# A bias term of the cross-attention scores, from one product for all heads instead of eight

## The chip, the cores and the metric

The kernel runs on the 8 cores of one Trainium2 chip, all with the same program. Each core has five engines with their own instruction streams: TensorE (PE; its weight loads are shown as PEld), VectorE (DVE), ScalarE (ACT), GpSimd (POOL) and SyncE (SP, which here only issues transfers). They wait for each other through semaphores. The metric is the device time of the slowest core in microseconds (us). Times that follow are medians of several runs; the profile is of one further execution, on its slowest core, core 7.

## What is computed

One decoder layer on 4 batches of 256 rows with 128 channels: a causal self-attention with 16 heads, a cross-attention with 16 heads of 64 channels over 1601 context rows, and a gated feed-forward block. The part that matters here is the scores of the cross-attention:

```python
q = (query @ Wq + bq).reshape(b, sq, N_HEAD, KEY_DIM)
k = (key @ Wk + bk).reshape(b, key.shape[1], N_HEAD, KEY_DIM)
scores = jnp.einsum('bqhd,bkhd->bhqk', q, k) / TEMP
attn = jax.nn.softmax(scores, axis=-1)
```

Here `query` is the layer-normed result of the self-attention. The bias `bk` adds to every score of one query and one head the same number, q . bk, for that head. The kernel scores the raw context against a folded query (q times Wk, per head), and then needs q . bk for each of its 128 rows and each of 16 heads. It enters the bias column that ScalarE adds inside the exponential.

## The kernel before

Each core takes 128 query rows. All the loads are issued by SP at the start in one order (lines 238 to 261): x, the mask, the self-attention's weights, `w_wq`, the context, `w_po`, the three small bias tables (`bq_c`, `bk_c`, `bv_c`: 128 partitions by 8 head pairs), `w_wk`, `w_wo`, `w_wv`, then the context once more in rows (`keys_raw`, two transfers), then three rows of 128 numbers that are each read once for every partition (`bo_row`, `gamma_all`, `beta_all`), then the integer weights of the feed-forward block.

The order of work is written out by hand. Self-attention comes first. It ends in a sum of eight products in PSUM bank 3 (`project_self`, L474, which also holds the residual), which releases `ys_mm`. From there VectorE takes mean and variance (L860, L863, L866), GpSimd makes the inverse root (L280), VectorE writes `xn1` (L967), TensorE turns it (L592) and VectorE copies it to `xt1` (L982). Meanwhile TensorE folds weights (L495, L359) as far as it can before it must wait for `xn1`; the rest of the folding stands behind L592. ScalarE rounds the context rows (L709), which wait for `keys_raw`.

From `xt1` come the first folded query (L597; rounded at L761 by ScalarE; its remainder at L989 by VectorE, in `query_rest`), the queries of the first eight heads (`cross_q`, L506), the scores of head 0 (L535, L536, L539), and then `bk_share(0, 4)` (L522): for each head pair, one product of the queries `q_c` with a table `bk_heads` of two columns. GpSimd makes this table from `bk_c` with two copies (L320, L321); they release `bk_done`. VectorE copies the eight sums out of PSUM twice, once scaled (`copy_share`, L999, L1000), before it forms the exponential's bias (L1021, L1023). `bk_share(4, 8)` for the other eight heads follows in the loop over heads at u = 1, into bank `ps_z`, between two steps of that loop, and has its own `copy_share(1, ...)` on VectorE. The weighted sum that reuses that bank, and the ninth head's bias, wait for it (`t_done` at 2).

The loop over 16 heads then runs: scores of the next head (`scores`), transposes of this head's probabilities (`turn`, L548), and, one head pair behind, their product with the context rows (`weigh`, L558). ScalarE takes the exponentials (L785) and rounds the transposed probabilities (L796); VectorE takes row maxima (L1004) and the remainders (L1032). Every f32 product of TensorE stands in the profile as two matmuls.

Of the kernel before, what the change touches and what calls it, by code (L numbers as in the profile page):

```python
# [5 lines left out]
ALU = mybir.AluOpType  # L6
# [11 lines left out]
P = 128  # L18


def decoder_layer(nc, x, mask, ctx_t, ctx_k, pq, pk, pv, po, wq, bq_t, wk_t, bk_t, wv_t, bv_t, wo, bo, gamma, beta,
# [27 lines left out]
    with ExitStack() as ctx:  # L49
        def sb(name, shape, dt=F32):  # L50
            return ctx.enter_context(nc.sbuf_tensor(name, shape, dt))
# [4 lines left out]
        def sem(name):  # L56
            return ctx.enter_context(nc.semaphore(name))
# [21 lines left out]
        head_win = sb("head_win", [P, P + H])  # L79
        bk_heads, bq_heads = sb("bk_heads", [P, NP, 2]), sb("bq_heads", [P, 2])  # L80

# [3 lines left out]
        w_vo = sb("w_vo", [P, H, D])  # L85
        gate_w, up_w = sb("gate_w", [P, HID]), sb("up_w", [P, HID])
        down_w = sb("down_w", [P, HT, D])
        ctx_hi, ctx_lo = sb("ctx_hi", [P, SKP], F32R), sb("ctx_lo", [P, SKP], F32R)
# [49 lines left out]
        ident_done, identb_done = sem("ident_done"), sem("identb_done")  # L138
        blank_done = sem("blank_done")
        ones_done, pad_done, bk_done, bv_done = sem("ones_done"), sem("pad_done"), sem("bk_done"), sem("bv_done")  # L140
        ctxhi_done, ctx_split, keyshi_done, keys_split = (sem(n) for n in ("ctxhi_done", "ctx_split", "keyshi_done",
# [92 lines left out]
        def _(sp):  # L234
# [17 lines left out]
            load(wo_got, w_wo[:, :, :], wo.rearrange("(c p) d -> p c d", p=P))  # L252
            load(wv_got, w_wv[:, :, :], wv_t)
            load(keys_got, keys_raw[:, 0:FT, :], ctx_k[0:FT * P].rearrange("(i p) d -> p i d", p=P))
            load(keys_got, keys_raw[0:KL, FT, :], ctx_k[FT * P:SK])
# [12 lines left out]
        def _(pool):  # L268
# [29 lines left out]
            pool.wait_ge(ones_done, 1)  # L298
            then(pool.memset(bk_heads[:, :, :], 0.0))
            then(pool.memset(bq_heads[:, :], 0.0))  # L300
# [16 lines left out]
            for a in range(2):  # L317
                rows = slice(a * DK, (a + 1) * DK)
                then(pool.tensor_copy(bq_heads[rows, a:a + 1], bq_c[rows, 0:1]))
            then(pool.tensor_copy(bk_heads[0:DK, :, 0], bk_c[0:DK, :]))  # L320
            pool.tensor_copy(bk_heads[DK:P, :, 1], bk_c[DK:P, :]).then_inc(bk_done, 1)  # L321
            pool.wait_ge(bk_done, 1)

            inverse_root(2)

            then(pool.memset(ones[:, :], 1.0))
            pool.wait_ge(wo_got, 16)
# [16 lines left out]


            pool.wait_ge(ffn_got, 48)
            for k, (scaled, whole) in enumerate(((gate_w[:, :], gate_int[:, :]), (up_w[:, :], up_int[:, :]),
# [5 lines left out]
        def _(pe):  # L353
# [164 lines left out]

            def bk_share(first, last, bank):

                for p in range(first, last):
                    mm = pe.matmul(bank[:, 2 * (p - first):2 * (p - first) + 2], q_c[:, p, :], bk_heads[:, p, :],  # L522
                                   start=True, stop=True)
                mm.then_inc(t_mm, 1)

# [35 lines left out]
            def weigh(j, first, last):  # L561

                if first == 0 < last:
                    pe.wait_ge(ptlo_done, TG * (2 * j + 2) - 1)
                    if j == 0:
                        pe.wait_ge(qflo_done, 5)
                        pe.wait_ge(t_done, 2)
# [37 lines left out]
            pe.wait_ge(qflo_done, 1)  # L605
            bk_share(0, 4, ps_t[0][:, :])
            pe.wait_ge(vo_cp, 4)
# [5 lines left out]
            for u in range(H):  # L613
# [7 lines left out]
                if u + 1 < H:  # L621
# [25 lines left out]
                    if u == 1:  # L647
                        fold_queries(5)
# [196 lines left out]
        def _(dve):  # L845
# [86 lines left out]
            def weigh_values(g, weighed):  # L932
# [60 lines left out]

            def copy_share(k, first, last, bank):

                dve.wait_ge(t_mm, k + 1)
                heads = slice(2 * first, 2 * last)
                share = bank[:, 0:2 * (last - first)]
                dve.tensor_copy(t_bk[:, heads], share)  # L999
                dve.tensor_scalar(t_bk8[:, heads], share, TEMP, None, ALU.mult).then_inc(t_done, 1)  # L1000

# [7 lines left out]
            def exp_bias(u):  # L1009
# [3 lines left out]
                dve.wait_ge(dve_step, third)  # L1013
                if u == 8:
                    dve.wait_ge(t_done, 2)
                three = mark(first_maxima(u))
                if u == 0:
                    copy_share(0, 0, 4, ps_t[0][:, :])
                    dve.wait_ge(t_done, 1)
# [23 lines left out]
            def add_head(j, a):  # L1043
# [19 lines left out]
            for u in range(H):  # L1063
# [15 lines left out]
                if u == 0:  # L1079
                    query_rest(4)  # L1080
                if u == 1:
                    copy_share(1, 4, NP, ps_z)
                if u == 2:
# [121 lines left out]
```

## Time and profile before

| | |
|---|---|
| median of 3 runs | 154.93 us (154.88 to 155.06) |
| the profiled execution: its own time | 155.3 us |
| the profiled execution: span of its slowest core, core 7 | 153.7 us |
| spans of the eight cores | 152.2 to 153.7 us |
| TensorE busy, share of the span | 94% |
| VectorE, ScalarE, GpSimd busy | 68%, 61%, 15% |

The span runs from the first to the last instruction of a core; some 1.6 us of the time lie around it. A busy share is the time in which an engine had work, over the whole span. In the rows "idle" is the time in which the engine had nothing just before the instruction, and behind the arrow stands what ended it. Transfers all finish in the first 36 us.

### The profile page before, as it was taken

What the parts mean: (1) busy time and instruction counts of PE and PEld (TensorE: products, weight loads), DVE (VectorE), ACT (ScalarE), POOL (GpSimd) and SP (SyncE); (2) the same over time, 40 slices, a digit from 0 to 9 for tenths busy, and PEclk for the clock granted to TensorE, in tenths of its full rate; (3) what the DMA queues carried; (4) which work ended last, traced back from release to release, by engine and by line L of the source; (5) the groups of instructions that cost most, each with busy time, mean ns of one, the idle gap of its engine ahead of it and who ended that gap; (6) DMA issues with size and microseconds to landing.
All of it is one profiled execution on the core that took longest, in us unless ns stands there. A gap on an engine that the chain in (4) does not pass through costs nothing.

```text
span 153.7 us, 3651 instructions; the slowest of 8 cores (152.2 to 153.7 us)
## 1 busy us (share of the span) xinstructions
PE 144.1 (94%) x1058; PEld 128.3 (84%) x1058; DVE 105.1 (68%) x303; ACT 94.1 (61%) x268; POOL 23.1 (15%) x36
## 2 busy tenths in 40 slices
PE   6499996999989999999999999999999999999883
PEld 6497874899777899999999989999999999999452
DVE  0506696437888698786887877878778687554632
ACT  0041898187876965957768578495585866845050
POOL 2413365188850000000000000000000000000000
PEclk9959999999999999999999999999999999999999
DMA  4799986570000000000000000000000000000000
GB/s 65 162 354 296 278 214 193 82 166 0 0 0 6 0 0 0 4 2 0 0 6 0 0 0 4 0 0 6 2 0 0 0 4 0 0 4 2 0 0 17
DMA packets 7136, 7.18 MB, mean 47 GB/s; under 512 B 781, under 2 KB 5966, under 8 KB 7118
## 3 DMA queue, kind: packets, MB, share of 16 engines
q1 hardware_dynamic: 7118, 6.96, 17.3%
q8 instruction: 9, 0.15, 0.4%
q14 instruction: 9, 0.07, 0.2%
HBM read 6.89 MB, written 0.07 MB: 45 GB/s over the span
## 4 chain that ended last, share of the span: by engine, by line
PE 85%; DVE 4%; issue 3%; ACT 3%; DMA 2%; POOL 1%; DVEq 0%; POOLq 0%; ACTq 0%
PE ps_zy L558 21%; PE ps_t L548 15%; PE ps_s L535 9%; PE ps_s L539 8%; PE ps_s L536 8%; PE ps_s L372 3%; PE ps_s L558 3%; ACT w_vo L735 3%; PE ps_s L402 2%; PE ps_zy L583 2%; DMA x_in<-in_x 2%; PE ps_t L394 2%; PE ps_zy L515 1%; PE ps_s L474 1%; POOL rstd L280 1%
## 5 line engine op out<-in xcount | busy, mean ns | idle before, releaser
L796 ACT ACTIVATE pt_hi<-ps_t 128x512 fp32r<-128x512 f32 x64 | 32.5, 516 | 29.3 <-PE ps_t L548 29.0
L1004 DVE TENSOR_REDUCE mx<-ps_s 128x1 f32<-128x288 f32 (+1 forms) x64 | 35.2, 570 | 14.1 <-PE ps_s L539 14.1
L1032 DVE TENSOR_TENSOR pt_lo<-ps_t,pt_hi 128x512 fp32r<-128x512 f32 x64 | 36.1, 581 | 3.6 <-ACT pt_hi L796 3.6
L785 ACT ACTIVATE probs<-ps_s,ebias 128x512 f32<-128x512 f32 (+1 forms) x64 | 37.5, 595 | 0.4 <-DVE ebias L1023 0.2
L548 PE MATMUL ps_t<-ident,probs 128*128 128x128 f32 (+1 forms) x208 | 32.5, 273 | 0.8 <-DVE pt_lo L1032 0.7
L548 PEld LDWEIGHTS ps_t<-ident,probs 128*128 128x128 f32 (+1 forms) x208 | 25.1, 140 | 4.2 <-issue 2.0
L558 PE MATMUL ps_zy<-pt_hi,keys_hi 128*128 128x256 f32 (+1 forms) x91 | 26.9, 296 | 0.0
L558 PE MATMUL ps_zy<-pt_hi,keys_lo 128*128 128x256 f32 (+1 forms) x91 | 25.7, 283 | 0.0
L558 PE MATMUL ps_zy<-pt_lo,keys_hi 128*128 128x256 f32 (+1 forms) x91 | 25.7, 283 | 0.0
L535 PE MATMUL ps_s<-ctx_hi,qf_hi 128*128 128x288 f32 (+1 forms) x64 | 25.4, 397 | 0.1
L539 PE MATMUL ps_s<-ctx_hi,qf_lo 128*128 128x288 f32 (+1 forms) x64 | 22.1, 345 | 0.0
L536 PE MATMUL ps_s<-ctx_lo,qf_hi 128*128 128x288 f32 (+1 forms) x64 | 22.0, 344 | 0.0
L558 PEld LDWEIGHTS ps_zy<-pt_lo,keys_hi 128*128 128x128 f32 (+1 forms) x91 | 17.3, 190 | 0.6
L558 PEld LDWEIGHTS ps_zy<-pt_hi,keys_hi 128*128 128x128 f32 (+1 forms) x91 | 17.1, 188 | 0.6
L558 PEld LDWEIGHTS ps_zy<-pt_hi,keys_lo 128*128 128x128 f32 (+1 forms) x91 | 17.2, 189 | 0.0
L535 PEld LDWEIGHTS ps_s<-ctx_hi,qf_hi 128*128 128x128 f32 x64 | 12.1, 188 | 1.7 <-issue 0.5
L539 PEld LDWEIGHTS ps_s<-ctx_hi,qf_lo 128*128 128x128 f32 x64 | 12.0, 188 | 1.4
L785 ACT ACTIVATION_READ_ACCUMULATOR probs<-ps_s,ebias 128x1 f32 x64 | 13.1, 205 | 0.0
L536 PEld LDWEIGHTS ps_s<-ctx_lo,qf_hi 128*128 128x128 f32 x64 | 12.2, 190 | 0.1
L735 ACT ACTIVATE w_vo<-w_vo,nmx 128x256 f32<-128x256 f32 x16 | 7.9, 497 | 1.0 <-DVE nmx L904 1.0
L378 PE MATMUL ps_t<-fill 128*128 128x128 bf16 x55 | 5.6, 285 | 1.5 <-DVE fill L883 1.5
L894 DVE COPY probs<-ps_s 128x512 f32<-128x512 f32 x4 | 2.8, 692 | 5.7 <-PE ps_s L402 5.7
(174 smaller groups left out, 193.1 us busy)
## 6 DMA issues: line engine op xcount, KB each, us to landing
ctx_raw<-in_ctx_t SPq DMA_DIRECT2D x1, 800.5 KB, 11.7
keys_raw<-in_ctx_k SPq DMA_DIRECT2D x1, 768.0 KB
w_pq<-in_pq SPq DMA_DIRECT2D x2, 256.0 KB, 6.8
w_pk<-in_pk SPq DMA_DIRECT2D x2, 256.0 KB, 6.9
w_pv<-in_pv SPq DMA_DIRECT2D x1, 512.0 KB, 8.4
w_wq<-in_wq SPq DMA_DIRECT2D x1, 512.0 KB, 9.8
w_po<-in_po SPq DMA_DIRECT2D x1, 512.0 KB, 12.4
w_wk<-in_wk_t SPq DMA_DIRECT2D x1, 512.0 KB, 7.4
```

The costliest lines, as they stand in the source:

```text
L372: pe.matmul(bank, ident_b[:, :], blank[:, :], start=True, stop=True)
L378: pe.matmul(ps_t[1][:, 0:P], fill[:, :], fill[:, :], start=True, stop=True)
L535: pe.matmul(dst, qf_hi[:, u, :], ctx_hi[:, keys], start=True, stop=False)
L536: pe.matmul(dst, qf_hi[:, u, :], ctx_lo[:, keys], start=False, stop=False)
L539: pe.matmul(dst, qf_lo[:, u, :], ctx_hi[:, keys], start=False, stop=True).then_inc(s_mm, 1)
L548: mm = pe.transpose(ps_t[g % 2][0:n, (i % 4) * P:(i % 4 + 1) * P], probs[:, u % 2, i * P:i * P + n], ident[:, :])
L558: return pe.matmul(z, c[0:n, i, :], pt[0:n, j % 2, i, :, :].rearrange("p a n -> p (a n)"), start=first, stop=last)
L735: act.activation(turned_sign, turned_sign, ACT.Exp, bias=nmx[:, 4 * g + i:4 * g + i + 1], scale=-1.0, accum_out=sums_s[:, 4 * g + i:4 * g ...
L785: act.activation(probs[:, u % 2, CUTS[c]:CUTS[c + 1]], ps_s[:, c, 0:w], ACT.Exp, bias=ebias[:, u:u + 1], scale=TEMP, accum_out=sums[:, u, ...
L796: act.activation(hi, src, ACT.Copy).then_inc(pthi_done, 1)
L1004: return dve.tensor_reduce(mx[:, u, c:c + 1], ps_s[:, c, 0:chunk_width(c)], AX.X, ALU.max)
L1032: dve.tensor_tensor(lo, src, hi.bitcast(F32), ALU.subtract).then_inc(ptlo_done, 1)
```

## The change

The products `q_c` times `bk_heads` go. Since q = x Wq + bq, the wanted number is x . (Wq bk) + bq . bk, per head. SP loads `bk` whole, 1024 numbers, into each of the 128 partitions (512 KB written, as a row that is read once for every partition), between `w_wv` and `keys_raw`. VectorE multiplies it by `w_wq`, 1024 elements per partition, and later sums each head's 64 elements into `wq_bk` (128 x 16). TensorE multiplies `xt1` by `wq_bk` and adds, through a matrix of ones, the products bq * bk that GpSimd now writes into `b_prod` in place of the copies. So all 16 heads come at once, where the first eight came before. The new row lies in the space of the feed-forward weights, which GpSimd writes much later.

```diff
+            load(bkall_got, ffn_w[:, 0:HV], bk_t.rearrange("r c -> (r c)").partition_broadcast(P))
             load(keys_got, keys_raw[:, 0:FT, :], ...)
...
-            then(pool.tensor_copy(bk_heads[0:DK, :, 0], bk_c[0:DK, :]))
-            pool.tensor_copy(bk_heads[DK:P, :, 1], bk_c[DK:P, :]).then_inc(bk_done, 1)
+            then(pool.tensor_tensor(b_prod[0:DK, :, 0], bk_c[0:DK, :], bq_c[0:DK, :], ALU.mult))
+            then(pool.tensor_tensor(b_prod[DK:P, :, 1], bk_c[DK:P, :], bq_c[DK:P, :], ALU.mult))
+            pool.memset(ones[:, :], 1.0).then_inc(bk_done, 1)
             pool.wait_ge(bk_done, 1)
             inverse_root(2)
-            then(pool.memset(ones[:, :], 1.0))
...
+            pool.wait_ge(wqbk_done, 1)
             pool.wait_ge(ffn_got, 48)
...
-            def bk_share(first, last, bank):
-                for p in range(first, last):
-                    mm = pe.matmul(bank[:, 2 * (p - first):2 * (p - first) + 2], q_c[:, p, :], bk_heads[:, p, :], ...)
+            def bk_share(bank):
+                pe.wait_ge(wqbk_done, 1)
+                pe.matmul(bank[:, 0:H], xt1[:, :], wq_bk[:, :, :].rearrange("p c a -> p (c a)"), start=True, stop=False)
+                pe.matmul(bank[:, 0:H], ones[:, :], b_prod[:, :, :].rearrange("p c a -> p (c a)"), start=False,
+                          stop=True).then_inc(t_mm, 1)
...
             (loop over heads, u == 1)
-                        bk_share(4, NP, ps_z)
...
             (VectorE, behind the copy of the last quarter of o_self_t, L960)
+            dve.wait_ge(wq_got, 16)
+            dve.wait_ge(bkall_got, 16)
+            turned_wq = w_wq[:, :].rearrange("p (c r) -> p r c", r=P)
+            bk_times_wq = mark(dve.tensor_tensor(bk_all, bk_all, turned_wq, ALU.mult))
             dve.wait_ge(ys_mm, 1)
             moments([ps_s[:, 3, 0:P]])
...
             (VectorE, behind the copy to xt1, ahead of query_rest(0))
+            dve.wait_ge(dve_step, bk_times_wq)
+            dve.tensor_reduce(wq_bk[:, :, :], bk_all.rearrange("p (a r) c -> p c a r", a=2), AX.X,
+                              ALU.add).then_inc(wqbk_done, 1)
             query_rest(0)
...
             (VectorE, loop over heads, u == 1)
-                    copy_share(1, 4, NP, ps_z)
```

The waits for `t_done` at 2 (TensorE's at the first weighted sum, VectorE's at head 8) go as well. `copy_share` now copies 16 columns instead of 8, once. In the product `w_wq` is read with a step of 128 elements (512 bytes), because `bk`'s row is laid out with the head pair innermost; the sum reads with a step of 8 elements (32 bytes).

## Rows read from the trace of the kernel before

**Rows 1.** The page, its chain of work that ended last, share by engine.
```profile
PE 85%; DVE 4%; issue 3%; ACT 3%; DMA 2%; POOL 1%; DVEq 0%; POOLq 0%; ACTq 0%
```
**Rows 2.** The chain in order of time: start us, us, what.
```profile
27.16 1.37 PE ps_s L474 x12
...
31.93 0.64 PE ps_t L597 x4
```
**Rows 3.** VectorE's timeline: start us, us, line, what, [idle before <- releaser].
```profile
27.26 0.42 DVE L960 COPY q_c<-ps_zy 128x256 f32<-128x256 f32 x1 [0.78 <-PE ps_zy L464]
28.62 0.30 DVE L860 BATCH_NORM_STATS2 stats<-ps_s 128x6 f32<-128x128 f32 x1 [0.94 <-PE ps_s L474]
...
31.17 0.29 DVE L982 COPY xt<-ps_t 128x128 f32<-128x128 f32 x1 [0.55 <-PE ps_t L592]
32.93 0.61 DVE L989 SCALAR_TENSOR_TENSOR qf_lo<-ps_t,kq_bias,qf_hi 128x128 fp32r<-128x128 f32 x2 [1.47 <-ACT qf_hi L761]
```
**Rows 4.** Groups of instructions: count | busy us, mean ns | idle before.
```profile
L1004 DVE TENSOR_REDUCE mx<-ps_s 128x1 f32<-128x512 f32 x10 | 6.9, 690 | 2.8 <-PE ps_s L539 2.8
L936 DVE TENSOR_TENSOR o_self<-ps_t,w_diag 128x256 f32<-128x256 f32 x4 | 1.6, 422 | 0.2
...
L328 POOL TENSOR_TENSOR bv_wo<-w_wo,bv_c 128x1024 f32<-128x1024 f32 x1 | 1.9, 1896 | 0.2 <-POOL ones L326 0.2
```
**Rows 5.** SP's timeline of issues.
```profile
14.29 0.43 SPq L236 DMA_DIRECT2D w_wo<-in_wo  x1
14.76 2.44 SPq L236 DMA_DIRECT2D w_wv<-in_wv_t  x1
```
**Rows 6.** Transfers: count, KB, us from issue to landing.
```profile
w_wo<-in_wo SPq DMA_DIRECT2D x1, 512.0 KB, 12.2
w_wv<-in_wv_t SPq DMA_DIRECT2D x1, 512.0 KB, 13.0
...
beta_all<-in_beta SPq DMA_DIRECT2D x1, 64.0 KB, 6.0
```
**Rows 7.** Core 6, the same views: issue and landing of `w_wv`, VectorE's L860.
```profile
14.89 1.67 SPq L236 DMA_DIRECT2D w_wv<-in_wv_t  x1
...
w_wv<-in_wv_t SPq DMA_DIRECT2D x1, 512.0 KB, 10.8
...
28.53 0.30 DVE L860 BATCH_NORM_STATS2 stats<-ps_s 128x6 f32<-128x128 f32 x1 [0.93 <-PE ps_s L474]
```
**Rows 8.** TensorE's timeline, around L592 and the two shares.
```profile
30.77 0.30 PE L592 MATMUL ps_t<-ident,xn 128*128 128x128 f32 x1 [0.20 <-DVE xn L967]
...
35.51 0.95 PE L522 MATMUL ps_t<-bk_heads,q_c 128*128 128x2 f32 x8
...
50.76 0.32 PE L548 MATMUL ps_t<-ident,probs 128*65 128x128 f32 x1
```
**Rows 9.** The timelines of ScalarE, VectorE and GpSimd, single lines.
```profile
31.42 0.84 ACT L709 ACTIVATE keys_hi<-keys_raw 128x768 fp32r<-128x768 f32 x1
...
37.37 0.21 DVE L1023 TENSOR_SCALAR ebias<-nb,t_bk 128x1 f32<-128x1 f32 x1
...
49.60 1.28 DVE L1032 TENSOR_TENSOR pt_lo<-ps_t,pt_hi 128x512 fp32r<-128x512 f32 x2
...
29.61 0.55 POOL L280 TENSOR_TENSOR rstd<-var,nhalf 128x1 f32<-128x1 f32 x1 [3.97 <-DVE var L866]
```
**Rows 10.** Stretches: us, busy of PE, PEld, DVE, ACT, POOL, PEclk, DMA share, GB/s.
```profile
8.00:9.00 1.00, 1.00 (x13) 1.00 (x11) 0.00 (x0) 1.00 (x1) 0.32 (x3) 0.50 1.06 401
...
24.00:25.00 1.00, 0.00 (x0) 0.00 (x0) 0.52 (x3) 1.00 (x6) 0.67 (x3) 1.00 0.81 241
...
29.00:30.00 1.00, 1.00 (x16) 0.98 (x18) 0.53 (x3) 0.45 (x2) 0.39 (x1) 1.00 0.73 77
```
**Rows 11.** TensorE's timeline, L394 twice: early and later.
```profile
9.10 2.02 PE L394 MATMUL ps_t<-xt,w_pq 128*128 128x128 f32 x8
...
13.99 1.16 PE L394 MATMUL ps_t<-xt,w_pq 128*128 128x128 f32 x8
```

More of the change, by code:

```diff
@@ L79, in decoder_layer @@
         head_win = sb("head_win", [P, P + H])
-        bk_heads, bq_heads = sb("bk_heads", [P, NP, 2]), sb("bq_heads", [P, 2])
+        b_prod, bq_heads = sb("b_prod", [P, NP, 2]), sb("bq_heads", [P, 2])
+        wq_bk = sb("wq_bk", [P, NP, 2])
         wq_turned, w_qk, kq_bias = sb("wq_turned", [P, P]), sb("w_qk", [P, 2, P]), sb("kq_bias", [P, 2])
@@ L85, in decoder_layer @@
         w_vo = sb("w_vo", [P, H, D])
-        gate_w, up_w = sb("gate_w", [P, HID]), sb("up_w", [P, HID])
-        down_w = sb("down_w", [P, HT, D])
+        ffn_w = sb("ffn_w", [P, 2 * HID + HT * D])
+        gate_w, up_w = ffn_w[:, 0:HID], ffn_w[:, HID:2 * HID]
+        down_w = ffn_w[:, 2 * HID:].rearrange("p (c d) -> p c d", d=D)
+        bk_all = ffn_w[:, 0:HV].rearrange("p (r c) -> p r c", c=NP)
         ctx_hi, ctx_lo = sb("ctx_hi", [P, SKP], F32R), sb("ctx_lo", [P, SKP], F32R)
@@ L139, in decoder_layer @@
         blank_done = sem("blank_done")
+        bkall_got, wqbk_done = sem("bkall_got"), sem("wqbk_done")
         ones_done, pad_done, bk_done, bv_done = sem("ones_done"), sem("pad_done"), sem("bk_done"), sem("bv_done")
@@ L298, in _ @@
             pool.wait_ge(ones_done, 1)
-            then(pool.memset(bk_heads[:, :, :], 0.0))
+            then(pool.memset(b_prod[:, :, :], 0.0))
             then(pool.memset(bq_heads[:, :], 0.0))
@@ L517, in fold_queries @@
                 mm.then_inc(qf_mm, 1)
-            def bk_share(first, last, bank):
-                for p in range(first, last):
-                    mm = pe.matmul(bank[:, 2 * (p - first):2 * (p - first) + 2], q_c[:, p, :], bk_heads[:, p, :],
-                                   start=True, stop=True)
-                mm.then_inc(t_mm, 1)
+            def bk_share(bank):
[3 more added lines that the diff above has]
+                          stop=True).then_inc(t_mm, 1)
             def scores(u, c):
@@ L566, in weigh @@
                         pe.wait_ge(qflo_done, 5)
-                        pe.wait_ge(t_done, 2)
                         pe.wait_ge(keys_split, len(KEY_PARTS))
@@ L605, in _ @@
             pe.wait_ge(qflo_done, 1)
-            bk_share(0, 4, ps_t[0][:, :])
+            bk_share(ps_t[0][:, :])
             pe.wait_ge(vo_cp, 4)
@@ L645, in _ @@
                         pe.wait_ge(qflo_done, 5)
-                        bk_share(4, NP, ps_z)
-                    if u == 1:
                         fold_queries(5)
@@ L992, in query_rest, with copy_share @@
                     dve.tensor_tensor(lo, src, hi.bitcast(F32), ALU.subtract).then_inc(qflo_done, 1)
[L994 to L1000, printed above, removed]
+            def copy_share(share):
+                dve.wait_ge(t_mm, 1)
+                dve.tensor_copy(t_bk[:, :], share)
+                dve.tensor_scalar(t_bk8[:, :], share, TEMP, None, ALU.mult).then_inc(t_done, 1)
             def maximum(u, c):
@@ L1013, in exp_bias @@
                 dve.wait_ge(dve_step, third)
-                if u == 8:
-                    dve.wait_ge(t_done, 2)
                 three = mark(first_maxima(u))
                 if u == 0:
-                    copy_share(0, 0, 4, ps_t[0][:, :])
+                    copy_share(ps_t[0][:, 0:H])
                     dve.wait_ge(t_done, 1)
@@ L1080, in _ @@
                     query_rest(4)
-                if u == 1:
-                    copy_share(1, 4, NP, ps_z)
                 if u == 2:
```

## The prediction

> **What bounds the kernel now.** I read the chain's shares first: TensorE holds 85% of what ended last [rows 1], so what counts is TensorE's own work and each wait in which it stands still. Then the chain in order of time, at the two places that the change touches early: the self-attention's last sums end at 28.53, and the first folded query starts at 31.93 [rows 2]. In between VectorE and GpSimd carry the chain, and TensorE only fills. It has little left to fill with: it stood idle 0.20 us before L592 [rows 8]. So whatever delays VectorE's L860 by some time delays everything behind it by that time; nothing after it waits for anything but TensorE's stream, so nothing gives it back. Third, VectorE's timeline: it is idle 0.94 us before L860 and 1.47 us before L989 [rows 3]. The change puts a long instruction into each of these two holes. Fourth, the transfers, because the first of these instructions also waits for a new load.
>
> **The first share of TensorE.** Eight matmuls of L522 leave and four come (two products, each two matmuls in the profile). The eight run from 35.51 to 36.46 by their records and hold 0.79 of the chain, as one overlaps the next; about 0.10 us each [rows 8]. They are set by their 128x128 weights, which the new ones load too, and 16 columns instead of 2 are few. So 4 x 0.10 = 0.40 us go. Could it be lost? VectorE's chain of the exponential's bias (to 37.58 [rows 9]) rests on its maxima, not on the share, but TensorE's next two pieces of work, folding and the other eight heads' queries, follow directly, and VectorE and ScalarE wait for them. Bounds 0.1 and 0.5; I take 0.40, because TensorE stands in one piece there.
>
> **The second share.** All eight matmuls go, 0.8 us. Late next is the transpose at 50.76 [rows 8], which needs a bank that VectorE frees with the first of the two remainders that start at 49.60 [rows 9]; one ends half-way, at about 50.25. So TensorE can start it some 50.3 instead of 50.76: 0.45 us of the 0.8. The whole 0.8 comes if VectorE follows earlier as well (its own two copies there go, 0.3 us, and come after those remainders, so it is not likely at once). Bounds 0.2 and 0.8, taken 0.45. Both shares together: -0.85 us.
>
> **GpSimd.** Two small products instead of two copies, and the memset of `ones` before instead of after the inverse root. It idled 3.97 us before that root [rows 9]; even at the root's own 0.55 us for each small product the three fit in. Cost nothing; without that idle it would be about 0.9 us. Its wait for the sum before the feed-forward weights costs nothing, as these are needed at the very end. The waits for `t_done` that leave had nothing to wait for.
>
> **The product of `bk` and `w_wq` on VectorE.** 1024 elements, f32. The trace has 0.422 us for 256 and 0.690 us for 512 elements [rows 4], thus 1.05 ns per element and 0.15 fixed: 1.22 us, of which some 0.08 overlaps with the next. VectorE is free at about 27.62 (L960 starts at 27.26, 0.42 [rows 3], less the overlap). If the load is there, the product ends for its successor at about 28.78, and L860 starts 0.15 us late. The lower bound is 0, were the reading from SBUF faster than from PSUM. The upper one is GpSimd's multiplication of as many elements, 1.90 us [rows 4], so 0.85 us late.
>
> **The load that it waits for.** This is the term that decides. `w_wv` was issued at 14.76 [rows 5] and landed 13.0 us later, at 27.8 [rows 6]; the new 512 KB are next in the same queue. The transfer ahead, `w_wo`, landed at 14.29 + 12.2 = 26.5 [rows 5, 6], so two transfers of 512 KB are 1.3 us apart when the queue runs full; at the 241 GB/s of a stretch that moves plain rows [rows 10] it would be 2.2 us. I take 1.4: `bk`'s row has landed at 29.15. The product then lies from 29.2 to 30.3, and L860 starts at 30.3 instead of 28.62: +1.7 us. On core 6 `w_wv` was there at 14.89 + 10.8 = 25.7, and L860 ran at 28.53 [rows 7]: with the load at 27.1 to 27.9 the product costs 0.15 to 0.6 us there. So it is a cost that each core pays by its own queue, and the time is that of the worst core, which in this execution was both the last and the one with the late queue. Bounds of this term: 0.15 (landed in time on the core that counts) and, for a source row that all partitions read, what the three small rows tell: 77 GB/s at a DMA share of 0.73 while they moved [rows 10], and 6.0 us for 64 KB of `beta_all` with its wait in the queue [rows 6]. 512 KB at 77 GB/s is 6.8 us, the load at 34.6, L860 at 35.7: +7.1 us. I stay near `w_wv`, since the new packets are as long as its own and the small rows' packets are an eighth of that.
>
> **The sum over `wq_bk`.** 1024 elements again, 1.22 us, from about 31.5 (L982 starts at 31.17 and takes 0.29 [rows 3]) to 32.7, in the hole that ends at 32.93: nothing. At 1.90 us it would end at 33.4 and cost 0.45 at most, less what TensorE still has to do before it wants the remainder. If VectorE's hole moves back, ScalarE's work moves with it, and the hole stays as wide.
>
> **What is pushed back in the queue.** `keys_raw`, the three small rows and the feed-forward weights come 1.4 to 2.2 us later. The first reader is ScalarE, which began at 31.42 [rows 9] without waiting, so the rows had landed by then and now land by 33.6 at the worst. The rounding takes 0.84 us, and what stands behind it, the rounding of L597's product, is wanted at 31.93 + 0.64 + 1.7 = 34.3 [rows 2] once the chain is late by 1.7. So at most 0.2 us, taken as 0; with the chain not late it could be more, but then the queue is not late either.
>
> **Sum.** -0.40 - 0.45 + 1.70 = +0.85 us on the profiled execution's 155.3 us (span 153.7 and 1.6 around it). The median before is 154.93, 0.4 below that execution. Carried over to it: **155.8 us**. Taken alone, this case spans 154.9 to 156.6.
>
> **Rivals.**
> A. *The load is early enough.* In executions in which the last core is not the one with the late queue, as core 6 would be, only 0.15 remains: -0.85 + 0.15 = -0.7, **154.2 us**. For it: core 6's 25.7; against it: it takes every one of the eight cores to be in time, or early by its other work, and core 7 was not.
> B. *The one source row is slow to read.* Place: the transfer into `bk_all`; it decides from the point where it takes more than some 2.5 us behind `w_wv`. Price by the small rows' 77 GB/s: +7.1 - 0.85 = +6.2, **161 us**; at half that price 158. For it: rows that moved at 77 GB/s where plain ones made 241 [rows 10]. Against it: they are short, and came at the queue's end.
> C. *Steps of 512 and 32 bytes slow VectorE.* No row of the trace has such a step. With GpSimd's 1.90 us for both instructions and the load in time: 0.85 + 0.3 - 0.85 = +0.3, **155.2 us**; on top of a late load, 156.8. The Trainium skill has such a rule, SBUF — State Buffer, section Door 1, in its note on cachelines: SBUF is read in lines of 16 bytes, and each access that goes to another line pays a penalty, so f32 may step by 4 elements for free. By it both new instructions pay on nearly every element. [...]
> D. *The clock falls.* TensorE would stand idle some 1.9 us before L592. Early in this execution, after two idle spells, the granted clock stood at 0.50 (1.2 GHz of 2.4) [rows 10], and eight matmuls took 2.02 us instead of 1.16 [rows 11]. After the idle stretch at 24 us it stayed 1.00 [rows 10]. If it falls for as long as those eight took, +0.9 on the forecast: 156.7.
>
> **How the numbers follow.** Chances: forecast 0.38, A 0.21, B 0.20, C 0.15, D 0.06. Two per mille of the time, 0.3 us, is about what a measurement tells from no change. Faster by more than that: A, and the lower edge of the forecast and C, 0.24 in all. Within it: 0.13, from the edges of A, C and the forecast. Slower: 0.63. The range runs from A, 154.1, to the lower half of B, 159.5; above it I leave some 0.1, below it less.
>
> **What would show it.** Right: VectorE's product starts right at the load's landing, some 1 to 2 us behind `w_wv`'s, on the last core; L860's idle time is then gone and a new one stands before the product, with the transfer as its releaser. TensorE's idle time before L592 grows from 0.20 to about 1.9. Both products of 1024 elements take 1.2 us. The new share holds 0.4 us, and TensorE's idle time just before the transpose at u = 1 is about 0.2 us. Wrong: the product starts at once behind L960 on all cores (A); the transfer lands over 3 us behind `w_wv` (B); the product or the sum takes 1.5 us or more (C); a granted clock of 0.50 after 30 us (D). If the chain at the two shares doesn't shrink by 0.6 to 1.2 us, my gain is wrong.

## The result, and the profile after

The changed kernel takes **163.5 us** (median of 4 runs, 162.3 to 165.2) against 155.0 before: 1.052 times as long (95% interval 1.0495 to 1.0546). The prediction said 155.8, 154.1 to 159.5. The sign was right, the size was not: +8.5 us where +0.85 was forecast. Some executions of most kernels here, the one before included, ran about 10% slower with the granted clock of one die down to some 0.82; the ratios and all ranges of times leave them out, the medians don't.

The last core is now core 1, with a span of 161.5 us; the others end between 156.2 and 160.4. All rows of after are of core 1. The page's chain by engine, which answers [rows 1]:

```profile
PE 72%; SPq 9%; DMA 7%; DVE 5%; issue 4%; ACT 0%; POOL 0%; DVEq 0%; ACTq 0%; POOLq 0%
```

TensorE's share fell from 85% to 72%, and a transfer and the queue that issues it hold 16%. So the chain now comes by the new load. Its issue and its time to landing, with `w_wv` ahead of it (against [rows 5, 6]):

```profile
15.04 1.90 SPq L240 DMA_DIRECT2D w_wv<-in_wv_t  x1
16.98 0.43 SPq L240 DMA_DIRECT2D ffn_w<-in_bk_t  x1
...
w_wv<-in_wv_t SPq DMA_DIRECT2D x1, 512.0 KB, 12.0
ffn_w<-in_bk_t SPq DMA_DIRECT2D x1, 512.0 KB, 11.8
```

16.98 + 11.8 = 28.8, against 15.04 + 12.0 = 27.0 for `w_wv`: 1.8 us behind. On the eight cores it is 1.2 to 2.0. VectorE's timeline of the same core, which answers [rows 3]:

```profile
25.86 0.42 DVE L963 COPY q_c<-ps_zy 128x256 f32<-128x256 f32 x1 [0.79 <-PE ps_zy L470]
28.89 1.92 DVE L968 TENSOR_TENSOR ffn_w<-ffn_w,w_wq 128x1024 f32<-128x1024 f32 x1 [2.61 <-DMA ffn_w<-in_bk_t]
30.72 0.29 DVE L863 BATCH_NORM_STATS2 stats<-ps_s 128x6 f32<-128x128 f32 x1
...
32.70 2.07 DVE L974 TENSOR_SCALAR xn<-x,mv,rstd 128x128 f32<-128x128 f32 x1 [0.94 <-POOL rstd L285]
35.48 0.29 DVE L989 COPY xt<-ps_t 128x128 f32<-128x128 f32 x1 [0.70 <-PE ps_t L597]
35.68 2.04 DVE L1055 TENSOR_REDUCE wq_bk<-ffn_w 128x16 f32<-128x1024 f32 x1
38.26 0.76 DVE L996 SCALAR_TENSOR_TENSOR qf_lo<-ps_t,kq_bias,qf_hi 128x128 fp32r<-128x128 f32 x2 [0.54 <-ACT qf_hi L764]
```

Three things stand here. The product waited for its load, as forecast (VectorE stood idle 2.61 us). It takes 1.92 us, the sum 2.04, not 1.22. And L974, which makes `xn1`, takes 2.07 us: it is the old L967, unchanged, and took 0.35 before. GpSimd's timeline says beside what (against [rows 9]):

```profile
32.04 0.55 POOL L285 TENSOR_TENSOR rstd<-var,nhalf 128x1 f32<-128x1 f32 x1 [7.43 <-DVE var L869]
32.80 1.90 POOL L333 TENSOR_TENSOR bv_wo<-w_wo,bv_c 128x1024 f32<-128x1024 f32 x1 [0.20 <-POOL rstd L285]
```

L333 runs from 32.80 to 34.70, L974 from 32.70 to 34.77. Before, the memset of `ones` lay between the root and this product. The root itself starts 1.32 us behind the statistics (32.04 against 30.72); before it was 29.61 against 28.62, 0.99 [rows 3, 9]. TensorE's timeline at the turn (L597, which was L592), at the one share, and at u = 1 (against [rows 8]):

```profile
34.92 0.45 PE L597 MATMUL ps_t<-ident,xn 128*128 128x128 f32 x1 [5.76 <-DVE xn L974]
...
42.26 0.29 PE L528 MATMUL ps_t<-wq_bk,xt 128*128 128x16 f32 x2
42.40 0.37 PE L529 MATMUL ps_t<-b_prod,ones 128*128 128x16 f32 x2
42.71 1.26 PE L521 MATMUL ps_zy<-q_c,w_wk 64*128 64x128 f32 x12
...
55.19 0.63 PE L554 MATMUL ps_t<-ident,probs 128*128 128x128 f32 x4 [0.51 <-DVE pt_lo L1035]
```

The wait of 0.20 us has become 5.76. The clock fell on it. Stretches, columns as in [rows 10]:

```profile
30.00:31.00 1.00, 0.00 (x0) 0.00 (x0) 1.00 (x2) 0.13 (x1) 0.00 (x0) 1.00 0.65 51
33.80:37.20 3.40, 2.28 (x14) 1.86 (x15) 2.70 (x3) 0.58 (x1) 2.97 (x4) 0.50 0.73 185
37.20:40.60 3.40, 3.40 (x16) 3.40 (x16) 1.22 (x3) 1.37 (x5) 2.20 (x2) 0.50 0.00 0
40.60:44.00 3.40, 3.40 (x26) 2.99 (x25) 2.74 (x9) 2.66 (x7) 1.05 (x1) 1.00 0.00 0
57.70:61.10 3.40, 3.40 (x11) 2.73 (x11) 0.91 (x3) 2.54 (x9) 0.00 (x0) 0.50 0.00 0
```

The granted clock is 0.50 (1.2 GHz of 2.4) from 33.8 to 40.6, while TensorE is full again from 35 us on, and once more for 3.4 us from 57.7. The first fall took 6.8 us on cores 0, 1, 2, 3, 5 and 7, 3.4 on 4 and 6; the second happened on 1, 2 and 5 alone.

**Where 7.9 us of span went** (core 1 after, 161.5, against core 7 before, 153.7). The turn is at 34.92 instead of 30.77, and the end lies 126.6 us behind the turn instead of 122.9:

| part | us | from |
|---|---|---|
| statistics late by load and product | +2.10 | 30.72 - 28.62; 0.70 of it are 1.92 instead of 1.22 us |
| root later behind the statistics | +0.33 | 1.32 - 0.99 |
| `xn1` | +1.72 | 2.07 - 0.35 |
| first fall of the clock | +2.6 | cores 0, 3, 7 end 125.4 behind the turn; 122.7 with a full clock (e5) |
| second fall | +1.3 | cores 1, 2, 5 end 126.6 to 126.7, cores 0, 3, 7 at 125.4 |
| shares and all the rest behind the turn | -0.1 | 122.75 (mean of e5's cores) against 122.84 (before's) |

### The profile page after: what moved, and what is told of

Its sections match the earlier page's. It is cut to its first block, busy times and chain, and to the rows that moved or that the text cites. A ratio compares the mean times of both kernels' runs of the same rounds, so it can differ in the third digit from the quotient of the medians.

```text
span 161.5 us, 3630 instructions; the slowest of 8 cores (156.2 to 161.5 us)
## 1 busy us (share of the span) xinstructions
PE 146.9 (91%) x1046; PEld 129.8 (80%) x1046; DVE 110.5 (68%) x303; ACT 94.4 (58%) x268; POOL 23.0 (14%) x36
## 4 chain that ended last, share of the span: by engine, by line
PE 72%; SPq 9%; DMA 7%; DVE 5%; issue 4%; ACT 0%; POOL 0%; DVEq 0%; ACTq 0%; POOLq 0%
PE ps_zy L564 20%; PE ps_t L554 14%; SPq L240 9%; PE ps_s L541 9%; PE ps_s L545 7%; PE ps_s L542 7%; DMA ffn_w<-in_bk_t 7%; PE ps_s L378 3%; PE ps_s L564 3%; PE ps_zy L588 2%; DVE xn L974 1%; DVE pt_lo L1035 1%; PE ps_s L512 1%; PE ps_zy L365 1%; PE ps_t L602 1%
## 5 line engine op out<-in xcount | busy, mean ns | idle before, releaser
L541 PE MATMUL ps_s<-ctx_hi,qf_hi 128*128 128x288 f32 (+1 forms) x64 | 26.3, 411 | 0.2
L545 PE MATMUL ps_s<-ctx_hi,qf_lo 128*128 128x288 f32 (+1 forms) x64 | 22.7, 355 | 0.0
L542 PE MATMUL ps_s<-ctx_lo,qf_hi 128*128 128x288 f32 (+1 forms) x64 | 22.7, 354 | 0.0
L541 PEld LDWEIGHTS ps_s<-ctx_hi,qf_hi 128*128 128x128 f32 x64 | 12.6, 196 | 1.7 <-issue 0.7
L545 PEld LDWEIGHTS ps_s<-ctx_hi,qf_lo 128*128 128x128 f32 x64 | 12.5, 195 | 1.5
L542 PEld LDWEIGHTS ps_s<-ctx_lo,qf_hi 128*128 128x128 f32 x64 | 12.7, 199 | 0.1
L384 PEld LDWEIGHTS ps_t<-fill 128*128 128x128 bf16 x55 | 5.3, 134 | 1.5 <-issue 1.4
```

The source lines that it names most:

```text
L384: pe.matmul(ps_t[1][:, 0:P], fill[:, :], fill[:, :], start=True, stop=True)
L541: pe.matmul(dst, qf_hi[:, u, :], ctx_hi[:, keys], start=True, stop=False)
L542: pe.matmul(dst, qf_hi[:, u, :], ctx_lo[:, keys], start=False, stop=False)
L545: pe.matmul(dst, qf_lo[:, u, :], ctx_hi[:, keys], start=False, stop=True).then_inc(s_mm, 1)
```

## The experiments

Thirteen kernels, in the order in which they ran. "Behind the turn" is the distance of a core's last instruction from TensorE's transpose of `xn1`; before, it is 122.66 to 122.91 us on the eight cores.

**e1, a memset behind the root.** The changed kernel, with one memset more.

```diff
             inverse_root(2)
+            then(pool.memset(spacer[:, :], 1.0))
```

> The changed kernel with one more GpSimd memset of 128x128 (a tile nobody reads) right behind the inverse root, where the memset of ones stood before the change. Theory P (port): in the changed kernel xn1 takes 2.07 us instead of 0.35 because GpSimd's product of w_wo and bv (1.90 us) now starts 0.2 us behind the inverse root and at the same time as xn1, and the two can't run beside each other; the memset with its wait gave VectorE the head start. Then xn1 is back at 0.35 us, TensorE's idle time before its transpose shrinks from 5.8 to about 4.0 us on a core with a late load (3.1 to 1.4 on one with an early load), and the time falls by 1.7 us or more, to about 161 (more if the clock falls for a shorter time: down to 159). Rival Q: xn1 is slow by VectorE's own doing (its statistics come behind a strided product): xn1 stays at 2.07 us and the time at 163.

Measured 159.0 us (four runs, 157.5 to 161.5), 1.023 times before (1.013 to 1.033), 4.5 us less than the changed kernel. VectorE and then GpSimd, core 4:

```profile
31.20 0.35 DVE L976 TENSOR_SCALAR xn<-x,mv,rstd 128x128 f32<-128x128 f32 x1 [0.96 <-POOL rstd L286]
...
30.54 0.55 POOL L286 TENSOR_TENSOR rstd<-var,nhalf 128x1 f32<-128x1 f32 x1 [4.78 <-DVE var L871]
31.21 0.20 POOL L332 MEMSET spacer<- 128x128 f32 x1
31.62 1.90 POOL L335 TENSOR_TENSOR bv_wo<-w_wo,bv_c 128x1024 f32<-128x1024 f32 x1 [0.21 <-POOL spacer L332]
```

`xn1` is back at 0.35 us, since it is done before L335 starts; a memset beside it does it no harm. The clock now falls on cores 2 and 6 only. The root is still late.

**e2, the kernel before with only this move.**

```diff
+            then(pool.memset(ones[:, :], 1.0))
             inverse_root(2)
-            then(pool.memset(ones[:, :], 1.0))
```

> The kernel before, with nothing changed but that GpSimd's memset of ones stands ahead of the inverse root, as in the changed kernel. Theory P: xn1 takes 2.07 us instead of 0.35, and with it the kernel gets 1.7 us slower, 156.7 (up to 158 if the clock falls in TensorE's idle time of 1.9 us). Rival Q: the time stays at 155.0 and xn1 at 0.35 us.

Measured 158.8 us (157.5 to 159.6), 1.024 times before (1.018 to 1.031). Core 0, VectorE and GpSimd:

```profile
29.13 2.07 DVE L966 TENSOR_SCALAR xn<-x,mv,rstd 128x128 f32<-128x128 f32 x1 [0.94 <-POOL rstd L280]
...
29.23 1.90 POOL L327 TENSOR_TENSOR bv_wo<-w_wo,bv_c 128x1024 f32<-128x1024 f32 x1 [0.20 <-POOL rstd L280]
```

So the move of one memset, which the prediction costed at nothing, costs about 3.7 us alone. In the profiled execution root and `xn1` take 2.05 us more on every core; on cores 0, 3 and 5 TensorE's clock fell for 3.4 us as well, and they end 124.5 us behind the turn, 1.6 later than the other five.

**e3, no steps.** `bk` as an input in the order of its columns, so that product and sum read and write neighbouring elements.

```diff
-            turned_wq = w_wq[:, :].rearrange("p (c r) -> p r c", r=P)
-            bk_times_wq = mark(dve.tensor_tensor(bk_all, bk_all, turned_wq, ALU.mult))
+            bk_times_wq = mark(dve.tensor_tensor(bk_all, bk_all, w_wq[:, :], ALU.mult))
```

> The changed kernel with bk read in its own order (head pair, channel) as a second input of 1024 numbers, so that neither the product nor the sum steps: both read one element after the other. Theory S (steps of 512 and 32 bytes cost): the product takes 1.22 us instead of 1.92 and the sum 1.2 instead of 2.04; the statistics start 0.7 us earlier on every core; the time falls by 0.7 us or more, to 162.5 or somewhat below. Rival R (two inputs from SBUF are slow by themselves, or data in SBUF are): the product stays near 1.9 us and the sum near 2.0, the time near 163.

The groups of the two instructions (count | busy us, mean ns | idle before):

```profile
L967 DVE TENSOR_TENSOR ffn_w<-ffn_w,w_wq 128x1024 f32<-128x1024 f32 x1 | 1.2, 1226 | 1.0 <-DMA ffn_w<-in_bk_row 1.0
L1054 DVE TENSOR_REDUCE wq_bk<-ffn_w 128x16 f32<-128x1024 f32 x1 | 1.2, 1209 | 0.0
```

1.92 becomes 1.23, 2.04 becomes 1.21. The prediction's 1.05 ns per element holds for neighbours; the steps of 512 and 32 bytes add 0.7 to 0.8 us per 1024 elements. Two runs took 161.5 and 162.2 us, against 162.3 to 165.2 of the changed kernel, so this is worth some 1 to 2 us of the 8.5; more than that so few runs don't say.

**e4, the shares alone.** No load, product or sum; e1's memset kept.

> The changed kernel without the load of bk's row, without the product and without the sum (wq_bk is set to zero at the start, so that this part of the result is left out), and with the memset behind the inverse root as in the first run: what is left of the change is TensorE's two products in place of sixteen matmuls and VectorE's one copy less. My prediction's term: -0.85 us, thus 154.1. Rival T, from the changed kernel's trace: the first share gives 0.3 to 0.4, the second nothing, since TensorE then waits for VectorE's remainders: 154.7. Rival U: with the matmuls of the second share gone, TensorE is idle long enough in the loop's first heads that its granted clock falls there for 3.4 us (as at 57.7 us on core 1 of the changed kernel), and the kernel without them is slower than before: 155.5 to 156.5.

Measured 154.93 us (154.3 to 156.0), 0.9992 times before (0.9964 to 1.002). All cores end 122.20 to 122.33 us behind the turn, 0.6 less than before, but the root is 0.33 late here too. Neither product, sum nor load is in this kernel, so none of them delays the root.

**e5, the hole filled.**

```diff
+            fillers(64)
             pe.wait_ge(xn_done, 1)
```

> The changed kernel with 64 products of 128 x 128 by zeros on TensorE right ahead of its wait for xn, the wait that was 5.76 us long at the turn; VectorE and GpSimd run as in the changed kernel. Theory that the fallen clock is a cost of its own beside the late xn: the granted clock stays 1.00 behind the turn, xn is as late as before (2.07 us for L974's instruction), and the time falls by what the slow stretch cost, about 2.5 us: 160 to 161.3 against the changed kernel's 163.5. Rival, that the late xn alone is the loss and the clock is only its sign: the clock may stay up, but the time stays at 163.

Its runs took 159.3, 160.1 and 161.2 us, 1.033 times before (1.028 to 1.038), about 3 us less than the changed kernel (the profiled executions: 160.1 against 163.2). TensorE on the last core, core 7:

```profile
29.51 3.75 PE L384 MATMUL ps_t<-fill 128*128 128x128 bf16 x64
35.55 0.30 PE L598 MATMUL ps_t<-ident,xn 128*128 128x128 f32 x1 [2.30 <-DVE xn L975]
```

The turn is as late as in the changed kernel, yet the granted clock stays at 1.00 behind it on all eight cores, and they end 122.7 to 122.8 behind the turn. The rival falls: the late turn costs twice, once by itself and once by the clock, and the second part can be bought back with work that does nothing.

**e6, the load earlier.** `bk`'s row issued between `w_wk` and `w_wo`: two loads earlier than in the change (the "four places" below are a slip).

```diff
+            load(bkall_got, ffn_w[:, 0:HV], bk_t.rearrange("r c -> (r c)").partition_broadcast(P))
             load(wo_got, w_wo[:, :, :], wo.rearrange("(c p) d -> p c d", p=P))
```

> The changed kernel with the load of bk as a row issued between the loads of w_wk and w_wo, four places earlier in the order of issue. Theory that the load costs only its own lateness behind w_wv (1.2 to 2.0 us by core): the wait ahead of the product goes, the statistics come 0 to 1.9 us earlier, TensorE's idle time at the turn shrinks by as much, product (1.92 us), xn (2.07 us) and GpSimd (1.32 us behind the statistics) stay: 161 to 162.3. Rival, that w_wv and w_wo then land as much later as the row came earlier, so that nothing is won: 163 to 164.

Two runs took 160.1 and 160.7 us. The row lands at 22.4 to 24.7, the product waits no more, and the statistics start at 27.2 to 29.0 instead of 28.0 to 30.9. More came back than the 161 expected, as the clock's falls got shorter too (3.4 us on four cores, where the changed kernel had that on two and 6.8 on the rest). The rival is there as well, though small here: `w_wv` lands at 26.6 to 29.1 instead of 22.7 to 27.7.

**e7, the ones at the head of GpSimd's list.** As e4, so without load, product and sum.

```diff
             then(pool.memset(b_prod[:, :, :], 0.0))
+            then(pool.memset(ones[:, :], 1.0))
```

> The kernel of the shares alone (no load, product or sum; q.bk's factor is zero), with the ones of b_prod's neighbour set at the head of GpSimd's list instead of just ahead of the root, so that the root follows a tensor_tensor as it did before the change. Theory that a memset just ahead of GpSimd's wait makes the root start later: the root is back at 0.99 us behind the statistics (1.32 with the memset ahead of it), all behind it 0.33 us earlier: 154.4 to 154.7. Rival, that the 0.33 us come from something else (the changed code's place or the wait itself): the root stays at 1.32 and the time at 154.9.

The root stays at 1.32: my theory of the nearby memset falls. Measured 154.67 us (154.3 to 154.7), 0.9962 times before (0.9949 to 0.9975), the lowest ratio of this study, but from a kernel that leaves the load, the product and the sum out.

**e8, costs taken off.** Natural order; the load ahead of `w_wo`; the product as two halves of 0.68 us, one ahead of L960's copy, one in the hole ahead of the statistics; e7's ones, e1's memset.

> The whole change with every cost found so far taken off it: bk in the natural order of its columns (so product and sum read and write without steps, 1.22 us each), its load ahead of w_wo, the product as two halves of 512 columns, one in VectorE's idle time ahead of L960's copy, one in that ahead of the statistics; the ones set at the head of GpSimd's list; and a memset between the root and the product of bv and wo, which keeps that product off xn. Theory: nothing is left on the way to xn, TensorE's clock stays up, and the shares give what they can: 154.3 to 154.9, against 155.0 before. Rival, that product or load delay the statistics by another way (a half of the product still ends behind the transposes, or the early load pushes w_wv): 155.5 to 157.

1.013 times before (1.009 to 1.018), three runs of 156.6 to 158.1. The rival won, by the load. TensorE on core 7:

```profile
30.04 2.08 PE L367 MATMUL ps_s<-w_wo,w_wv 64*128 64x128 f32 x16 [2.06 <-DMA w_wv<-in_wv_t]
```

`w_wv` landed at 29.0 to 30.4 on cores 0, 2, 5 and 7, and TensorE waited for it there; on core 7, the last, the clock then fell as well, for 6.8 us. The other four have no such wait and end 122.0 to 122.1 behind the turn: 0.7 to 0.8 us less than before. That is what the shares gave where nothing stood in their way (0.85 was forecast).

**e9, GpSimd's order of before.** The whole change, but the ones are set behind the root.

```diff
             inverse_root(2)
+            pool.memset(ones[:, :], 1.0).then_inc(bk_done, 1)
+            pool.wait_ge(bk_done, 2)
```

> The whole change, but with GpSimd's order of before kept: the ones are set behind the root, as they were, and TensorE's share waits for them there. Nothing else differs from the changed kernel. Theory: L974's xn takes 0.35 us again instead of 2.07 and the root starts 0.99 us behind the statistics instead of 1.32, so that the turn comes 2.06 us earlier, and TensorE's clock falls on fewer cores: 157.5 to 159.5, a little under e1's 159.0. Rival, that the root's 0.33 us belong to the rest of the change: the root stays at 1.32, and the time is e1's.

Measured 158.7 us (158.3 to 160.7), 1.022 times before (1.018 to 1.026). The root starts 0.97 to 0.99 us behind the statistics on every core, and `xn1` takes 0.35. So even with both repaired the load and the product are worth over 3 us on the last core, by their delay and the clock: core 2 has its statistics at 31.04 and a span of 157.1.

**e10, one memset at the head of GpSimd's list.** The kernel before, its first memset given twice.

> The kernel before with its very first GpSimd instruction, the memset of nhalf, given twice: one memset and one wait more at the head of GpSimd's list, some 25 us before the root, and nothing else. Theory that only the place of the root in GpSimd's list counts (all kernels with a late root have one memset and one wait more ahead of it): the root starts 1.32 us behind the statistics, and xn 0.33 us later. Rival, that the kind or the nearness of the added instruction counts: the root starts at 0.99, as before.

VectorE and GpSimd, core 4:

```profile
27.37 0.30 DVE L861 BATCH_NORM_STATS2 stats<-ps_s 128x6 f32<-128x128 f32 x1 [0.94 <-PE ps_s L475]
...
28.71 0.55 POOL L280 TENSOR_TENSOR rstd<-var,nhalf 128x1 f32<-128x1 f32 x1 [4.31 <-DVE var L867]
```

28.71 - 27.37 = 1.34, 0.35 more than before, and 1.34 to 1.35 on all eight cores. The theory of the place holds. The one run took 155.2 us, too few to put a time on it. Counting GpSimd's records in the trace, those of its waits too, the 65th starts 0.40 to 0.46 us behind the end of the wait ahead of it in all fifteen kernels; the root, where it has another place, starts 0.09 us behind it. Before, in e9 and in e11 to e13 the 65th is the memset of `ones`, for which nothing waits at once; in the changed kernel and all the others it is the root.

**e11, product and sum in pieces.** Natural order, the load where the change has it, GpSimd's order of before, the product as 320, 320 and 384 columns behind the copy of `x1`, behind `xn1` and behind the copy of `xt1`.

> The change with each cost taken off it, its load left where the change has it (behind w_wv, so that w_wv isn't pushed): bk in the order of its columns, so that nothing is read in steps; GpSimd's order of before; the product as three pieces in VectorE's idle stretches behind the copy of x1 (320 columns, in 0.61 us), behind xn (320 columns, in 0.55 us) and behind the copy of xt1 (384 columns); the sum as two halves of four tiles, one ahead of the rests of the first queries and one behind them. Theory: xn and the turn come where they came before, the clock stays up, and the two shares give 0.6 to 0.8 us: 154.1 to 154.6 against 155.0. Rival, that the pieces hold up what stands behind them (a piece of 320 columns over 0.55 us, the second half of the sum ahead of the maxima), or GpSimd's root through the port they share: 154.9 to 155.6.

Measured 155.8 us, 1.006 times before (1.003 to 1.009). Core 0, VectorE, then GpSimd:

```profile
28.38 0.48 DVE L975 TENSOR_TENSOR ffn_w<-ffn_w,w_wq 128x320 f32<-128x320 f32 x1
29.38 0.35 DVE L985 TENSOR_SCALAR xn<-x,mv,rstd 128x128 f32<-128x128 f32 x1 [0.52 <-POOL rstd L285]
...
30.49 1.97 DVE L975 TENSOR_TENSOR ffn_w<-ffn_w,w_wq 128x384 f32<-128x384 f32 x1
...
28.41 0.86 POOL L285 TENSOR_TENSOR rstd<-var,nhalf 128x1 f32<-128x1 f32 x1 [3.92 <-DVE var L871]
...
30.15 1.90 POOL L334 TENSOR_TENSOR bv_wo<-w_wo,bv_c 128x1024 f32<-128x1024 f32 x1 [0.21 <-POOL ones L330]
```

The rival won, with 0.2 us more than it allowed. The root beside the first piece takes 0.86 us instead of 0.55, the piece beside L334 takes 1.97 where e13's of the same size takes 0.55. So the collision runs both ways and hits this instruction form as well as `xn1`'s.

**e12, one memset at the head of VectorE's list.** e9 with a place more.

```diff
+            dve.memset(shift[:, :], 0.0)
             dve.memset(spare[:, :], 0.0).then_inc(spare_done, 1)
```

> The kernel of e9 (the whole change, GpSimd's order of before) with one memset more of a spare column at the head of VectorE's list, 50 us ahead of the place in question. In e9, as in the changed kernel, VectorE's record 188 (its semaphore records counted) is the second maximum of u = 1; it starts 0.41 us behind the end of its wait, where others start 0.06 us behind it, and TensorE then waits 0.49 us instead of not at all. Theory that the place in VectorE's list costs this (as place 65 of GpSimd's list cost the root 0.34 us in e10): place 188 now falls on the wait itself, the maximum starts at 16.1 us behind the turn instead of 16.5, TensorE's idle of 0.49 us goes, and a core with a full clock ends 122.2 to 122.4 us behind its turn instead of 122.65. Rival, that the sum or the product makes that maximum late: it stays at 16.5 and the end at 122.65.

The second maximum of u = 1 on core 1, first in e9, then in e12:

```profile
47.07 0.69 DVE L1011 TENSOR_REDUCE mx<-ps_s 128x1 f32<-128x512 f32 x1 [0.62 <-PE ps_s L547]
```

```profile
47.17 0.69 DVE L1013 TENSOR_REDUCE mx<-ps_s 128x1 f32<-128x512 f32 x1 [0.27 <-PE ps_s L548]
```

e9's turn is at 30.57 and e12's at 31.02, so it starts at 16.50 and 16.15 behind the turn: 0.35 earlier, and its idle time is 0.35 less. TensorE's wait of 0.48 us goes, and the seven cores with a full clock end 122.39 to 122.55 behind the turn instead of 122.64 to 122.72. That is a little above the 122.2 to 122.4 expected. Here too it is the place: VectorE's 188th record. The profiled execution took 159.9 us, no less than e9's: on core 7 the row of `bk` landed only at 30.5, and the clock fell there for 3.4 us. The gain of 0.2 us is thus seen behind the turn, not in the time.

**e13, pieces kept apart.** e11 with 384 columns behind `xn1`, 640 behind the copy of `xt1`, and GpSimd's product held back.

```diff
+            pool.wait_ge(wqbk_done, 1)
             pool.wait_ge(wo_got, 16)
```

> The kernel of e11 without what delayed it: no piece of the product beside the root (384 columns behind xn, 640 behind the copy of xt1), GpSimd's bv_wo held back until the first half of the sum is done (its keys' rests were read only from 51.7 us on, some 11 us after they were ready), and one memset more at the head of VectorE's list for the place in it. Theory: root 0.99 us behind the statistics, 0.55 us long; the second piece takes some 0.85 us instead of 1.97, the first rests of the queries come at most 0.3 us late, and the shares give what they gave in e8: a core ends 122.1 to 122.5 us behind its turn, 154.2 to 154.7 against 155.0 before. Rival, that the first rests, late behind the sum, hold up the scores and so take the shares' gain: 122.7 to 123.1 behind the turn, 154.9 to 155.4.

Measured 155.03 us, 0.9987 times before (0.9956 to 1.0018); its runs took 153.4 to 156.6. Root at 0.99 and 0.55 long, pieces of 0.55 and 0.82 us, clock full on all cores, and six of the eight end 122.1 to 122.3 behind the turn. The other two pay for loads. On core 6 the row of `bk` landed at 29.9, and `xn1`, which stands behind its wait, came 1.9 us late. On core 0 it was the keys, which stand behind the row in the queue; ScalarE:

```profile
32.10 0.84 ACT L716 ACTIVATE keys_hi<-keys_raw 128x768 fp32r<-128x768 f32 x1 [2.06 <-DMA keys_raw<-in_ctx_k]
32.85 0.61 ACT L768 ACTIVATE qf_hi<-ps_t,kq_bias 128x128 fp32r<-128x128 f32 x2
```

L768 stands behind L716 in ScalarE's list, and TensorE waited 1.37 us for it. So in this execution six cores hide the arithmetic of the change and end 0.6 to 0.7 us sooner behind the turn than before; the last two, which set the time, are late by its traffic.

## Why the prediction was wrong, step by step

**What bounds the kernel** held. The delay ahead of the turn came through undiminished: the two cores compared differ by exactly 2.10 + 0.33 + 1.72 at the turn.

**The first share** held as to its size: the folding starts 0.45 us behind the share (42.26 to 42.71), where before it started 0.88 behind the eight matmuls (35.51 in [rows 8]):

```profile
36.39 1.26 PE L515 MATMUL ps_zy<-q_c,w_wk 64*128 64x128 f32 x12
```

That is 0.43 us, with 0.40 forecast. In e4, without the sum, all of it is seen: the share starts 4.74 us behind the turn as before, and the folding 5.18 instead of 5.62.

**The second share** did not come in the changed kernel: at full clock it ends 0.1 us earlier behind the turn, not 0.85. The size of both shares together was nearly right for a kernel with nothing in its way (0.6 to 0.8 on e8's and e13's clean cores). The transposes at u = 1 were named as late next; unforeseen was that VectorE itself would be late there. Its maximum starts at 53.75 behind 0.64 us of idle time, by its place in the list (0.2 us at the end, e12). About 0.3 more goes with the sum of 2.04 us, under "The sum" below.

**GpSimd, "cost nothing"** is the step that failed most. It asked whether GpSimd had time for its work; it had. It did not ask what stood behind the moved memset, and beside whom that would now run. The memset's 0.20 us, with 0.46 of idle time ahead of it and 0.21 behind (core 1 before), had been what let `xn1` through ahead of L328 (now L333). Price: 1.72 us at `xn1` on all cores, with 0.33 at the root 2.05, and its part in the clock. Alone the move costs 3.7 (e2), and the changed kernel without it takes 158.7 instead of 163.5 (e9).

The Trainium skill has the rule, in SBUF — State Buffer, section SBUF: two separate sides: VectorE and GpSimd share a pair of ports under an exclusive lock, and whichever starts first holds it for the whole instruction; VectorE asks for it in a mode that uses both ports for one input, or with two SBUF inputs while GpSimd's instruction reads SBUF. VectorE: DVE Perf Modes, section Mode 2×_2P, adds that `tensor_scalar` from SBUF may use that mode. The traces agree that one side is held up for about the whole length of the other: `xn1` takes 2.07 us beside 1.90, a piece of the product 1.97 beside 1.90. By recorded start the order differs: `xn1`'s record begins 0.10 us ahead of GpSimd's in the changed kernel and in e2, and it still is the one that is held up. Whether the port was taken at the recorded start no run here shows.

**The product, 1.22 us**, was a mis-sized term: 1.92, just over its own upper bound of 1.90. Rival C had the mechanism, with prices 0.02 and 0.14 us short of what was measured, and the same number of elements without steps takes 1.23 (e3). The Trainium skill's note on cachelines (SBUF — State Buffer, section Door 1), by which each access to a new line of 16 bytes pays, agrees with these runs: with the steps 1.92 and 2.04 us, without them 1.23 and 1.21.

**The load** held: 1.8 us behind `w_wv` on the last core, 1.2 to 2.0 on all, against 1.4. B is out: its limit was 2.5 us. A is true of cores 4 and 6, where the product did not wait, and it needed all eight; on the other six it waited 0.25 to 2.61 us.

**The sum** was also longer, 2.04 for 1.22, and "nothing" held only for the shorter one. On core 1 it is hidden (0.54 us idle behind it), where the slow clock makes room. At full clock it is not. Here are the sum and the share, first on core 1 of e12 (turn at 31.02), then on core 1 of e8 (turn at 29.82):

```profile
31.63 2.02 DVE L1059 TENSOR_REDUCE wq_bk<-ffn_w 128x16 f32<-128x1024 f32 x1
36.05 0.29 PE L531 MATMUL ps_t<-wq_bk,xt 128*128 128x16 f32 x2
```

```profile
30.44 1.21 DVE L1057 TENSOR_REDUCE wq_bk<-ffn_w 128x16 f32<-128x1024 f32 x1
34.57 0.29 PE L530 MATMUL ps_t<-wq_bk,xt 128*128 128x16 f32 x2
```

The share starts 5.03 us behind the turn with the long sum, 4.75 with the short one; it is 5.00 to 5.06 on every core at full clock in e1, e5, e9 and e12, and 4.73 to 4.75 before, in e4 without a sum and on e8's four clean cores. So the steps in the sum cost 0.3 us there and take most of the first share's gain; the prediction's bound for a long sum was 0.45.

**What is pushed back** was taken as 0 and is 0 in the changed kernel, though ScalarE waited for the keys until 33.54, behind the 31.42 of [rows 9]. The argument for it does not hold: "with the chain not late it could be more, but then the queue is not late either". In e13 the chain was in time on core 0 and the keys were not.

**The clock**, rival D with 0.06, is the second large miss: +2.6 on core 1 and +1.3 for the second fall, where +0.9 was priced for an idle time of 1.9 us. The idle time was 5.76, and the clock stayed down for 6.8 us, most of it with TensorE full. The error came from taking it as one rival among others. It follows from the wait at the turn, so it belonged on top of every case in which the chain is late by microseconds. e9 shows it with no more than load and product in the way: three of its cores stood idle for 2.73, 3.24 and 3.84 us at the turn, and the clock fell on all three. The other five stood idle for 1.02 to 1.09 us, and it did not fall there at the turn. In between it is open: with 2.26 to 2.31 us (e2, core 2 of e1, core 3 of e12) it fell on 4 of 10 cores, and the prediction had put the wait at 1.9.

With the terms as measured (3.9 is the clock), the prediction's own sum would be -0.1 + 2.10 + 0.33 + 1.72 + 3.9 = 7.95 on 155.3: 163.3, where the profiled execution took 163.2.

**What stays open.** Why the clock fell at u = 1 on some cores. It did so on 9 of the 48 cores profiled in the changed kernel and in e1, e3, e5, e6 and e9, which all have TensorE's two waits of 0.5 and 0.38 us there, and on none of the others. With the first wait gone (e12) it fell on no core of eight; that is too few to call it shown. Which instruction gets the shared ports, and what in the hardware makes a start late by its place, are open too.

## What to carry to other kernels

Moving an instruction that "has time" moves what stands behind it too: look up what that now runs beside on the engine that shares its ports, and whether the critical engine is reading SBUF at that moment. Multiply through SBUF in the order in which both operands lie; for 1024 f32 elements a step of 32 or 512 bytes cost 0.7 to 0.8 us. And when a sum says that TensorE will wait for some microseconds, add the slow clock behind the wait at once, or fill the wait with empty products (about 3 us here).

## What was not expected of the hardware

**A start that is late by its place in the list.** The 65th record of GpSimd starts some 0.35 us later behind its wait than the root does at other places, be it the root or a memset (e10), and VectorE's 188th does so too (e12). On VectorE the 444th, 256 behind it, starts 0.40 us behind its wait in the kernel before. When the place falls on a wait that is long anyway it costs nothing. So any edit that changes the number of instructions ahead of a critical one can gain or lose 0.3 us by itself, where the change had 0.85 to give; what lies behind it in the hardware these runs do not show.

**Empty work that pays.** 64 products by zeros in a hole of TensorE left the late turn where it was and still took about 3 us off the time.
